# Attention block on one core: key blocks 0 to 3 turned by TensorE, key blocks 4 to 17 turned by VectorE and DMA, for all three query blocks

### What is the reference?

```python
# x: (8, 256, 48, 48) float32; w1, w2, w3: (128, 256); w4: (256, 128)
x_theta = conv1x1(x, w1, b1).reshape(B, 2304, 128)
x_phi   = conv1x1(x, w2, b2).reshape(B, 128, 2304)
x_g     = conv1x1(x, w3, b3).reshape(B, 2304, 128)
att = softmax(einsum('bnc,bcm->bnm', x_theta, x_phi), axis=-1)
y   = einsum('bnm,bmc->bnc', att, x_g).reshape(B, 128, 48, 48)
out = x + conv1x1(y, w4, b4)
```

### What does the change do?

TensorE now transposes key blocks 0 to 3 of all three query blocks, one key block with three transposes per tick in ticks 0 to 3, 12 transposes a step in place of 18. Key blocks 4 to 17 of all three query blocks go through VectorE squares: six `turn_span` per step, each of seven key blocks, and 32 moves per step (16 for query blocks 0 and 1, 16 for query block 2; SyncE issues 12 of each, ScalarE 4 of each). The exponentials are cut at key blocks 0, 4, 11 and 18, the first part is taken last, and those of the last query block start one tick later. The `pt_hi` and `pt_lo` operations are on all three query blocks: one key block (384 columns) in the first four ticks, two key blocks (768 columns) after that. `x_hi` and `x_lo` have two slots in place of three, chunks of x are loaded a step earlier in SyncE's order, and three of the six `phi_lo` pieces are taken on GpSimd in the step after. The loads of g wait for the counter of weighed pairs.

```diff
--- before.py
+++ after.py
@@ -42,20 +42,26 @@
     UNIT = COLS
     UNITS = PIX // UNIT
     PARTS = 3
-    PART = PIX // PARTS
+    NEAR = 4
+    EDGES = (0, NEAR, (NEAR + BLOCKS) // 2, BLOCKS)
+    ORDER = (1, 2, 0)
     STEP_UNITS = GROUP * UNITS
     DUBS = UNITS // 2
     STEP_DUBS = GROUP * DUBS
     PAIR = 2
     PAIRS = BLOCKS // PAIR
+    NEAR_PAIRS = NEAR // PAIR
+    FAR = BLOCKS - NEAR
+    FAR_PAIRS = PAIRS - NEAR_PAIRS
     TURNED = 2
     RING = 3
     XS = 3
+    HS = 2
     RES = 2
     LAG = 4
     GPARTS = 6
     GPART = BLOCKS // GPARTS
-    assert GPART * MID == COLS and PART == BLOCKS // PARTS * MID
+    assert GPART * MID == COLS and NEAR % PAIR == 0 and (NEAR + BLOCKS) % 2 == 0 and STEPS % HS == 0
     assert MID == P and PIX == BLOCKS * MID and BLOCKS == GROUP * STEPS and PIX == UNITS * UNIT
     assert UNITS % 2 == 0 and BLOCKS % PAIR == 0 and (STEP_DUBS * STEPS) % 2 == 0 and PAIRS % RING == 0
     assert STEPS % RES == 0 and STEPS % XS == 0 and STEPS % 2 == 0 and LAG <= PAIR * (RING - 1)
...
@@ -72,27 +78,30 @@
     unit_tick = [t for t, n in enumerate((2, 2, 2, 2, 2, 2, 1, 1, 1, 1, 1, 1)) for _ in range(n)]
     UNITS_AT = {t: [u for u in range(STEP_UNITS) if unit_tick[u] == t] for t in range(T_PROJ)}
     DUBS_AT = {t: [u // 2 for u in UNITS_AT[t] if u % 2] for t in range(T_PROJ)}
-    EXP_AT = {unit_tick[UNITS * (q + 1) - 1] + 1 + p: (q, p) for q in range(GROUP) for p in range(PARTS)}
+    EXP_FROM = (3, 6, 13)
+    EXP_AT = {EXP_FROM[q] + i: (q, part) for q in range(GROUP) for i, part in enumerate(ORDER)}
+    assert all(EXP_FROM[q] > unit_tick[UNITS * (q + 1) - 1] for q in range(GROUP))
 
     T_SUM, T_YT, T_TURN, T_HI, T_LO, T_OUT, T_STORE = 2, LAG, 8, 9, 10, (T_PROJ + 1, T_PROJ + 4), 1
     PHI_AT = {8: (0,), 10: (1,), 12: (2,), 14: (3,), 16: (4,), 17: (5,)}
+    PHI_LO_AT = {8: (0,), 11: (1,), 15: (2,), BLOCKS: (3, 4), BLOCKS + 1: (5,)}
     HALF = STEPS // 2
 
 
-    G_AT = [(GPART * (part + 1) + LAG + 1) // 2 * 2 for part in range(GPARTS)]
+    USED = [(GPART * (part + 1) + 1) // PAIR for part in range(GPARTS)]
     assert len(unit_tick) == STEP_UNITS and max(unit_tick) < T_PROJ and max(EXP_AT) < BLOCKS and T_PROJ + 3 * 2 <= BLOCKS and SPLIT_STEP < STEPS - 1 and len(EXP_AT) == GROUP * PARTS
-    assert G_AT[-1] < 2 * BLOCKS
-
-    SPAN = BLOCKS // PARTS
-    SPAN_COLS = SPAN * QUAD
+    assert USED[-1] == PAIRS
+
+    SPAN = FAR // 2
     MOVED = 2
-    TURN_AT = {4 + q * PARTS + k: (q, k) for q in range(MOVED) for k in range(PARTS)}
-    ALONE = 2
-    MOVES = (QUADS + ALONE) * QUADS
-    X_AT = (3, 5)
-    LATE = [(0, 0), (0, 1)]
-    MOVE_AT = {max(TURN_AT) + 3 + i: [divmod(i + 2, QUADS)] for i in range(6)}
-    assert sum(MOVE_AT.values(), LATE) == [(r, b) for r in range(ALONE) for b in range(QUADS)] and max(MOVE_AT) < BLOCKS
+    TURN_AT = {4: (0, 1), 6: (0, 2), 7: (1, 1), 9: (1, 2), 14: (2, 1), 15: (2, 2)}
+    SPANS = len(TURN_AT)
+    X_AT = ((1, 2), (3, 5))
+    SQUARES = [(r, b) for r in range(QUADS) for b in range(QUADS)]
+    BY_SP = SQUARES[:12]
+    MOVE_AT = {max(TURN_AT) - 5 + i: (0, *rb) for i, rb in enumerate(SQUARES[12:])} | {BLOCKS - 1 + i: (1, *rb) for i, rb in enumerate(SQUARES[12:])}
+    SPANS_OF = (4, SPANS)
+    assert min(MOVE_AT) == 10 and max(MOVE_AT) < BLOCKS + NEAR - 1
...
@@ -122,8 +131,8 @@
         b3c = sb("b3c", [P, 1])
         b4c = sb("b4c", [P, KC])
         xc = sb("xc", [P, XS, KC, COLS])
-        x_hi = sb("x_hi", [P, XS, KC, COLS], F32R)
-        x_lo = sb("x_lo", [P, XS, KC, COLS], F32R)
+        x_hi = sb("x_hi", [P, HS, KC, COLS], F32R)
+        x_lo = sb("x_lo", [P, HS, KC, COLS], F32R)
         th_sum = sb("th_sum", [P, COLS])
         th_hi = sb("th_hi", [P, BLOCKS, MID], F32R)
         th_lo = sb("th_lo", [P, BLOCKS, MID], F32R)
@@ -137,7 +146,7 @@
         part_sum = sb("part_sum", [P, 2, GROUP, PARTS])
         row_sum = sb("row_sum", [P, GROUP])
         inv_sum = sb("inv_sum", [P, 2, GROUP])
-        quads = sb("quads", [P, MOVED, QUADS, BLOCKS, QUAD])
+        quads = sb("quads", [P, GROUP, QUADS, FAR, QUAD])
         pt_hi = sb("pt_hi", [P, RING, GROUP, QUADS, PAIR, QUAD], F32R)
         pt_lo = sb("pt_lo", [P, RING, GROUP, QUADS, PAIR, QUAD], F32R)
         y_t = sb("y_t", [P, COLS])
...
@@ -231,22 +240,29 @@
 
             return 2 * ((s + d) % 2)
 
-        def moved_pair(s, k):
-
-            return prob[:, s % 2, 0:MOVED, :].rearrange("p q (r t a) -> p q r (t a)", r=QUADS, t=BLOCKS)[
-                :, :, :, PAIR * k * QUAD:PAIR * (k + 1) * QUAD]
-
-        def ring_moved(tensor, k):
-
-            return tensor[:, k % RING, 0:MOVED, :, :, :].rearrange("p q r j a -> p q r (j a)")
-
-        def ring_turned(tensor, k):
-
-            return tensor[:, k % RING, MOVED, :, :, :].rearrange("p r j a -> p j r a")
-
-        def turned_pair(steps_before, k):
-
-            return ps_t[:, (PAIRS * steps_before + k) % TURNED, 0:PAIR * MID].rearrange("p (j r a) -> p j r a", j=PAIR, r=QUADS)
+        def far_pair(s, k):
+
+            at = PAIR * (k - NEAR_PAIRS) * QUAD
+            return prob[:, s % 2, :, NEAR * MID:].rearrange("p q (r x) -> p q r x", r=QUADS)[:, :, :, at:at + PAIR * QUAD]
+
+        def square(s, h, r, b):
+
+            at = NEAR * MID + r * FAR * QUAD
+            blocks = slice(0, MOVED) if h == 0 else slice(MOVED, GROUP)
+            return (prob[b * QUAD:(b + 1) * QUAD, s % 2, blocks, at:at + FAR * QUAD],
+                    quads[r * QUAD:(r + 1) * QUAD, blocks, b, :, :].rearrange("p q t a -> p q (t a)"))
+
+        def ring_far(tensor, k):
+
+            return tensor[:, k % RING, :, :, :, :].rearrange("p q r j a -> p q r (j a)")
+
+        def ring_near(tensor, t):
+
+            return tensor[:, t // PAIR % RING, :, :, t % PAIR, :]
+
+        def turned_block(t):
+
+            return ps_t[:, t % TURNED, 0:COLS].rearrange("p (q r a) -> p q r a", q=GROUP, r=QUADS)
 
         def ring_block(tensor, t):
 
...
@@ -272,27 +288,12 @@
                 sp.dma_start(res[:, s % RES, :, :],
                              pixels(x, row, s)).then_inc(res_loaded[s % RES], 16)
 
-            def move_first(steps_before, s):
-
-                sp.wait_ge(span_turned, MOVED * PARTS * steps_before + PARTS)
-                for r in range(ALONE):
-                    for b in range(QUADS):
-                        sp.dma_start(prob[b * QUAD:(b + 1) * QUAD, s % 2, 0, r * BLOCKS * QUAD:(r + 1) * BLOCKS * QUAD],
-                                     quads[r * QUAD:(r + 1) * QUAD, 0, b, :, :].rearrange("p t a -> p (t a)")
-                                     ).then_inc(block_moved, 16)
-
-            def move_both(steps_before, s):
-
-                sp.wait_ge(span_turned, MOVED * PARTS * (steps_before + 1))
-                for r in range(ALONE, QUADS):
-                    for b in range(QUADS):
-                        sp.dma_start(prob[b * QUAD:(b + 1) * QUAD, s % 2, 0:MOVED, r * BLOCKS * QUAD:(r + 1) * BLOCKS * QUAD],
-                                     quads[r * QUAD:(r + 1) * QUAD, :, b, :, :].rearrange("p q t a -> p q (t a)")
-                                     ).then_inc(block_moved, 16)
-                for r, b in LATE:
-                    sp.dma_start(prob[b * QUAD:(b + 1) * QUAD, s % 2, MOVED - 1, r * BLOCKS * QUAD:(r + 1) * BLOCKS * QUAD],
-                                 quads[r * QUAD:(r + 1) * QUAD, MOVED - 1, b, :, :].rearrange("p t a -> p (t a)")
-                                 ).then_inc(block_moved, 16)
+            def move_squares(steps_before, s, h, squares):
+
+                sp.wait_ge(span_turned, SPANS * steps_before + SPANS_OF[h])
+                for r, b in squares:
+                    into, source = square(s, h, r, b)
+                    sp.dma_start(into, source).then_inc(moved[h], 16)
 
             def store_g(n, c, first=False):
 
...
@@ -308,7 +309,7 @@
                 for i in range(2):
                     sp.wait_ge(g_out[i], 16 * (STEPS // 2) * (n + 1))
                 if not first:
-                    sp.wait_ge(turned, PAIRS * STEPS * n - PAIRS + G_AT[part] // PAIR + 1)
+                    sp.wait_ge(weighed, PAIRS * (STEPS * n - 1) + USED[part])
                 cols = slice(part * COLS, (part + 1) * COLS)
                 blocks = slice(part * GPART, (part + 1) * GPART)
                 sp.dma_start(g[:, blocks, :, :].bitcast(F32).rearrange("p b h m -> p b (h m)"),
...
@@ -334,23 +335,27 @@
                 store_g(0, c, first=True)
             for part in range(GPARTS):
                 load_g(0, part, first=True)
-            move_first(0, 0)
-            move_both(0, 0)
+            move_squares(0, 0, 0, BY_SP)
+            move_squares(0, 0, 1, SQUARES[:8])
+            load_chunk(1, 0, IMAGE)
 
             def step(n, s, first=False, last=False):
                 row, next_row = IMAGE * n, IMAGE * (n + 1)
-                for c, _t in proj_chunks(s, last):
-                    load_chunk(n + 1, c, next_row)
                 if s == 0 and not first:
```

(173 more changed lines are left out.)

14 lines of the change are left out of this document (6 added, 8 removed).

### What did one profiled run look like?

The page is one execution under the profiler, slowest core; times in us unless marked ns, Lnnn a source line. Parts: engine busy times, 40 slices in busy tenths (PEclk is TensorE's granted clock), DMA queues, the critical chain, the costliest instruction groups (busy, mean ns, idle before and its releaser), DMA issues.

```text
span 1324.6 us, 23234 instructions
## 1 busy us (share of the span) xinstructions
PE 1270.7 (96%) x7632; PEld 1233.8 (93%) x7632; DVE 1023.3 (77%) x2266; ACT 897.1 (68%) x2024; POOL 798.3 (60%) x616
## 2 busy tenths in 40 slices
PE   7799999999999999999999999999999999999996
PEld 7699999999999998999989999899999999988986
DVE  6777788778877787787878877787788877887882
ACT  4576676767666676677667766677667766666774
POOL 2267575666656666666656767567575675744444
PEclk9899999999999999999999999999999999999998
DMA  5557547664486445845557556656656565466453
GB/s 155 166 138 192 155 108 208 166 187 120 122 234 181 133 131 150 245 133 142 151 150 214 148 154 163 174 160 166 164 152 182 151 192 157 108 191 155 108 124 104
DMA packets 134679, 209.79 MB, mean 158 GB/s; under 512 B 22945, under 2 KB 79265, under 8 KB 134561
## 3 DMA queue, kind: packets, MB, share of 16 engines
q1 hardware_dynamic: 106976, 167.84, 47.3%
q10 hardware_dynamic: 27584, 40.46, 10.2%
HBM read 57.21 MB, written 37.75 MB: 72 GB/s over the span
## 4 chain that ended last, share of the span: by engine, by line
PE 70%; DVE 16%; POOL 7%; issue 2%; DMA 2%; ACT 1%; SPq 1%; ACTq 0%; DVEq 0%
PE ps_s L440 11%; PE ps_s L441 11%; PE ps_s L442 11%; PE ps_y L440 9%; PE ps_y L442 8%; PE ps_y L441 8%; DVE quads L805 7%; DVE prob L776 5%; PE ps_t L562 5%; PE ps_s L448 4%; POOL pt_lo L419 4%; POOL phi_lo L401 2%; DVE pt_lo L798 1%; DMA xc<-x 1%; PE ps_o L440 1%
## 5 line engine op out<-in xcount | busy, mean ns | idle before, releaser
L419 POOL TENSOR_TENSOR pt_lo<-prob,pt_hi 128x512 fp32r<-128x512 f32 x432 | 556.0, 1292 | 391.2 <-ACT pt_hi L715 390.8
L776 DVE TENSOR_SCALAR_CACHE_REDUCE prob<-ps_s 128x768 f32<-128x768 f32 x432 | 408.9, 948 | 121.1 <-PE ps_s L442 60.7
L639 ACT ACTIVATE prob<-prob,neg_max 128x768 f32<-128x768 f32 x432 | 401.7, 930 | 87.3 <-DVE neg_max L782 84.7
L440 PE MATMUL ps_y<-pt_hi,g 128*128 128x384 f32 x864 | 334.4, 387 | 25.9 <-POOL pt_lo L419 19.8
L715 ACT ACTIVATE pt_hi<-prob 128x512 fp32r<-128x512 f32 x432 | 271.3, 628 | 76.1 <-DMA prob<-quads 75.5
L711 ACT ACTIVATE pt_hi<-ps_t 128x256 fp32r<-128x256 f32 x432 | 164.3, 380 | 215.6 <-PE ps_t L562 207.5
L440 PE MATMUL ps_s<-phi_hi,th_hi 128*128 128x384 f32 x864 | 298.9, 346 | 6.2 <-DVE prob L776 4.9
L442 PE MATMUL ps_y<-pt_hi,g 128*128 128x384 f32 x864 | 295.8, 342 | 0.0
L441 PE MATMUL ps_y<-pt_lo,g 128*128 128x384 f32 x864 | 295.3, 342 | 0.0
L441 PE MATMUL ps_s<-phi_lo,th_hi 128*128 128x384 f32 x864 | 292.3, 338 | 0.0
L442 PE MATMUL ps_s<-phi_hi,th_lo 128*128 128x384 f32 x864 | 291.8, 338 | 0.0
(11 more groups left out here) (90 smaller groups left out, 1335.4 us busy)
## 6 DMA issues: line engine op xcount, KB each, us to landing
prob<-quads SPq DMA_DIRECT2D x384, 144.0 KB, 3.4
prob<-quads SPq DMA_DIRECT2D x480, 72.0 KB, 2.0
prob<-quads ACTq DMA_DIRECT2D x288, 72.0 KB, 3.4
xc<-x SPq DMA_DIRECT2D x48, 384.0 KB, 5.2
g_rows<-g_stage SPq DMA_DIRECT2D x48, 384.0 KB, 4.3
g<-g_rows SPq DMA_DIRECT2D x48, 384.0 KB, 5.8
res<-x SPq DMA_DIRECT2D x48, 384.0 KB, 4.3
out<-res ACTq DMA_DIRECT2D x47, 384.0 KB, 4.1
```

Of the source, the lines that this page charges most:

```text
L419: nc.gpsimd.tensor_tensor(ring_moved(pt_lo, k), moved_pair(s, k), ring_moved(pt_hi, k).bitcast(F32), ALU.subtract).then_inc(lo0_ready, 1)
L440: nc.tensor.matmul(dst, w_pair[0], x_pair[0], start=begin, stop=False)
L639: nc.scalar.activation(prob[:, s % 2, q, cols], prob[:, s % 2, q, cols], ACT.Exp, bias=neg_max[:, s % 2, q:q + 1], accum_out=part_sum[:, s ...
L776: nc.vector.tensor_scalar(prob[:, s % 2, q, part * 2 * UNIT:(part + 1) * 2 * UNIT].rearrange("p (u c) -> p u c", u=2), ps_s[:, at:at + 2, ...
```

### How fast was the old version?

| quantity | value |
|---|---|
| median time of 3 runs | 1325.55 us (1324.78 to 1325.98) |
| the profiled execution | 1326.49 us, span 1324.6 us, granted clock 0.994 |
| TensorE matmul busy | 1270.7 us (96%) |
| VectorE busy | 1023.3 us (77%) |
| ScalarE busy | 897.1 us (68%) |
| GpSimd busy | 798.3 us (60%) |
| chain that ended last | TensorE 70%, VectorE 16%, GpSimd 7% |
| DMA | 209.79 MB, mean 158 GB/s |
| moves of squares, issue to landing | 2.0 us (72 KB, SyncE), 3.4 us (144 KB, SyncE), 3.4 us (72 KB, ScalarE) |

### What did the forecast say?

The prediction took TensorE to bound most of the kernel: 1325.6 us, less 31.7 for transposes, plus 7 lost to SyncE's loop, less 4 around the split of phi, gives 1297 us, range 1280 to 1338.

### Faster or slower?

Run time went up by 5.7%.

The changed kernel takes 1400.36 us (median of 4 runs, 1397.82 to 1402.4) against 1325.76 us of the old kernel (4 runs): 5.7% slower, ratio 1.0572 with a 95% interval of 1.0557 to 1.0587. The profiled execution took 1401.81 us, its span is 1399.7 us.

The account below looks back on a forecast made before the run.

Parts of the forecast that it names:

- SyncE's loop: SyncE's moves through landing, ScalarE and VectorE: 25.0 us a step, against the 25.3 us that TensorE then needs.
- The 7 us set aside for the queue: Forecast term for gain lost to SyncE's loop, counted as 5 to 10 us, mainly in the step without projection.
- All of it on the path: TensorE: six transposes fewer save 0.66 us a step, 31.7 us over 48 steps, unless something else becomes the limit.
- The return around the split of phi: In the two steps around phi's split, held up by VectorE and GpSimd, lighter VectorE ticks return 1 to 2 us per image.
- The other side: SyncE's moves issue at 0.75 us, loop 28 us, 30 or more steps lengthen by 1 us: 1340 us; chance of slower 0.28.
- the 22 us that it gave TensorE in a step without projection: TensorE's need in a step without projection, about 22 us; SyncE's loop was to set that step's length instead.
- the widths' prices: Wider operations beside TensorE: GpSimd's 768-column subtractions 1.85 us each, VectorE's 896-column square turns about 1.1 us each; they fit.

### Why was the prediction wrong?

The prediction was 1297 us with a range of 1280 to 1338, and a chance of 0.66 for faster; the kernel took 1400.36 us against 1325.76. The direction was wrong, and the worst case that it named, 1340 us, was passed by 60.

**The main cause.** The change made SyncE's DMA queue longer and later, and GpSimd and TensorE wait for what stands at its end. SyncE issues 24 moves of transposed squares a step in place of 18, and the first of them 3.8 us later against the copy of the finished y that follows, since they wait for four square turns in place of three. In the last step of an image the load of x for the next step stands behind all 24. At one change of image it went out at 736.18 us, and GpSimd, which needs it at tick 1, began with it at 740.26 us, after a wait of 14.19 us. In the old kernel GpSimd's waits for x came to 4.3 us in all, now to 118.7 us. GpSimd took its operations in order here: the low part of the next pair of key blocks, whose high part was ready at 737.79 us, began at 743.92, behind both x operations. TensorE stopped for 2.10 us, for a part of g from the same queue, and for 5.16 us, for that low part (5.15 to 5.17 us at each of the six changes), and came back at a granted clock of 0.50 for some 3 us. The step at a change of image went from 25.79 to 34.79 us, 6 x 9.0 = 54 of the 76 us lost. With the one load of x put ahead of the second row of 12 moves, and nothing else changed, the kernel took 1368.89 us, 31.5 us less. With 12 of SyncE's 24 moves left out as well it took 1331.47 us, another 37.4 less. With all moves and half their bytes, beside the x load ahead, it took 1359.45 us, 9.4 us less, so most of the 37.4 hangs on the number of moves, not on their bytes.

**The step that failed: the queue was counted by moves only.** The prediction summed SyncE's loop in a step as two rows of 12 moves at 7.5 us each, one load, landing, ScalarE and VectorE to 25.0 us, just under the 25.3 us that TensorE was to need. Where no load of g stood in the queue that sum was near: three steps of the last image, which projects nothing, measured 25.4, 25.4 and 26.0 us, where they had been 24.7, 24.7 and 25.0, and 24.3 with 12 moves left out. The rows themselves took 7.5 to 9.2 us each, and both together 16.5 to 18.0 us in the last image, not 15.0. What the sum did not follow is what else stands in that queue and who waits for it. In the last step of an image the order is a row of moves, part 0 of g, a row of moves, part 1 of g, x. I read the diff's move of the x loads as earlier in the order; for this one step the load is behind both rows, as it was before behind 18 moves. Relative to ScalarE's copy of the finished y it was issued 3.5 us after it, 3.4 us before it in the old kernel, while its first use went from tick 3 to tick 1. The 7 us set aside for the queue in the forecast were 54 us at the changes of image and 12.1 us in the last image, where TensorE's longest wait, 8.9 us, stands in the last step.

**"All of it on the path": not so.** TensorE's six transposes fewer per step, at 0.11 us each, were to give 0.66 us in every step, 31.7 us in all. From step 1 to 2 and from step 3 to 4 of an image, with one chunk of x projected in each, it stayed at 25.99 and 26.03 us (25.97 and 25.96 before). The price agrees with one measurement: with 12 moves left out, the x load ahead and ScalarE's copy of y ahead of its exponential, one of the two took 25.3 us in all 7 images. But that kernel as a whole took 1321.3 us against 1325.33, so even there only 4.0 of the 31.7 us arrived. One thing that held them back is an order on ScalarE that I had not looked at: the high part of the last key block from TensorE (tick 3) now hangs on TensorE's transposes of that tick, an exponential of 1.03 + 0.19 us follows, and only then the copy of y, for which TensorE waits 39 times, 19.0 us in all. With that copy put first in the changed kernel, 9.1 us came back (1391.26 us). The rest did not: TensorE then waited for GpSimd 57 times, 73.1 us, where it had been 41 times and 67.7 us.

**The return around the split of phi** into high and low parts was forecast at 1 to 2 us an image, beside the transposes. The sum took only 4 us for it, though 8 images at that rate make 8 to 16. The two steps around the split went from 27.97 to 28.63 and from 25.08 to 24.28 us: together 0.1 us an image less, not even the 1.3 us of the transposes.

**The other side was priced too low.** For a loop of 28 us the prediction let 30 or more steps lengthen by 1 us. Against steps of 25.97 us that is 2.0 us each, some 60 us by the same count, so the upper bound did not follow from its own numbers. Nor does any run show the 22 us that it gave TensorE in a step without projection: the shortest of them with scores to compute took 23.6 us, in the kernels with the copy of y put first.

**What was right**: the widths' prices. GpSimd's 768 columns took 1.85 us, VectorE's 896 took 1.11 us, and the queue was named as the danger. The wider operations are not what slowed the kernel: with all of them in place, but 12 moves fewer and the x load ahead, it is within 0.45% of the old one. How much of the forecast saving they ate is not shown.

Open is what holds the step at a change of image at 27.1 us with 12 moves left out, against 25.8 us in the old kernel. The step after it stays at 25.9 us once the copy is first; there the chain of waits names a move that ScalarE issues itself at tick 2 (issued at 746.30, landed at 750.15 us, SyncE's last being out by 744.60), which no run issued earlier.

### What carries over to other kernels?

When a change adds DMAs to a queue, write out the queue's order for each kind of step, the odd ones at the ends of loops too, and for each entry behind the added ones find its first consumer and what that engine has standing behind the wait. A saving on the busiest engine arrives only if what feeds it has that much slack: check for each tick what now comes from the busy engine itself, goes through an in-order engine, and returns. Shares in the chain of waits should be tested before they are believed, and read against the part of the span that the chain covers. Here the way from step 1 to 2 and from step 3 to 4 of an image kept its 26.0 us when half of SyncE's moves was left out, although with all moves and the x load ahead SyncE's moves were 25 to 59% of the chain in each of these stretches.

### What did the runs show that was not expected?

- With the x load ahead, the chain gave SyncE's issues 33% of 1366 us, some 450 us. Leaving out half of SyncE's moves took them out of the chain (0%) and gave 37.4 us: a share of the chain is no measure of what its removal gives.
- In the changed kernel the chain gave them 18%, but it was followed back only to 622 us, over 55% of the span; 18 of 55 is the same third. Shares of two chains compare only if both cover the span.
- Stops of 2.10 and 5.16 us cost more than their length: the ten matmuls behind them, three transposes among them, took 3.0 us (745.77 to 748.79), where seven at 0.18 and three at 0.11 us make 1.6. Each stop of half a microsecond cost about 0.2 us more, since matmuls of 0.34 us usually start 0.18 us apart and this overlap is lost at the gap, and the first matmul behind it takes 0.42 us.
- A row of 12 moves with half their bytes takes as long to issue (7.8 to 7.9 us): half the bytes in 32 moves saved 9.4 us, 12 moves fewer saved 37.4 us.
